# State-space layer on eight cores: a lead-in scan two scans later, slab 1's product by GpSimd, identity made on chip, constants loaded as one tensor

**Trace summary.** How to read it: one execution, slowest core, us unless ns; L and a number is a source line. 1 busy time by engine, 2 the same in 40 slices (tenths; PEclk the granted TensorE clock), 3 DMA queues, 4 the chain that set the end, 5 groups by cost and what they waited for, 6 DMA issues and landing times.

```text
span 642.5 us, 7731 instructions; the slowest of 8 cores (639.8 to 642.5 us)
## 1 busy us (share of the span) xinstructions
PE 436.2 (68%) x1784; PEld 177.7 (28%) x1784; DVE 617.9 (96%) x355; ACT 517.8 (81%) x603; POOL 391.8 (61%) x326
## 2 busy tenths in 40 slices
PE   1574654543657675756697978888796979786864
PEld 1452110100213221224342323333242324232311
DVE  3988999999999999999999999999999999999996
ACT  2867889898999999786778887987787787995872
POOL 2856969699765797896346653725253254855543
PEclk9967765675759779787898998999898998999969
DMA  8899035643383226197315342363536341040006
GB/s 229 209 218 294 10 94 155 204 136 132 98 199 96 82 65 165 53 204 169 83 53 145 98 114 67 92 121 83 99 53 113 60 90 47 18 126 39 1 1 262
DMA packets 33996, 73.51 MB, mean 114 GB/s; under 512 B 11168, under 2 KB 11424, under 8 KB 33952
## 3 DMA queue, kind: packets, MB, share of 16 engines
q1 hardware_dynamic: 27904, 56.11, 27.1%
q0 software_dynamic: 5760, 16.78, 17.2%
q10 hardware_dynamic: 288, 0.14, 0.2%
HBM read 68.82 MB, written 16.78 MB: 133 GB/s over the span
## 4 chain that ended last, share of the span: by engine, by line
DVE 31%; ACT 27%; issue 24%; PE 12%; POOL 2%; DMA 1%; DVEq 1%; ACTq 0%; POOLq 0%
DVE grot L583 29%; ACT abar L726 15%; PE yp L997 4%; PE F L971 2%; PE F L956 2%; ACT sq L761 2%; PE F L980 2%; PE F L925 1%; ACT cos_bf L752 1%; DMA sq<-xin 1%; PE F L913 1%; ACT y_st L747 1%; ACT delta L713 1%; ACT sq L766 1%; DVE vps L534 1%
## 5 line engine op out<-in xcount | busy, mean ns | idle before, releaser
L726 ACT ACTIVATE abar<-delta,nega 128x1024 f32<-128x1024 f32 (+1 forms) x288 | 292.7, 1044 | 55.1 <-DVE grot L583 53.5
L583 DVE TENSOR_TENSOR_SCAN grot<-abar,gcar,vps 128x1024 bf16<-128x1024 f32 (+1 forms) x153 | 293.3, 1992 | 0.9 <-ACT abar L726 0.9
L997 PE MATMUL yp<-grot,dgr 128*128 128x512 bf16 x512 | 184.8, 437 | 160.4 <-DVE grot L583 135.2
L583 DVE TENSOR_TENSOR_SCAN grot<-abar,win,vps 128x1024 bf16<-128x1024 f32 (+1 forms) x122 | 257.9, 2182 | 2.8 <-ACT vps L733 1.8
L997 PEld LDWEIGHTS yp<-grot,dgr 128*128 128x128 bf16 x512 | 44.0, 101 | 273.6 <-issue 252.3
L1185 POOL TENSOR_TENSOR sq<-sq 128x512 f32<-128x512 f32 x32 | 44.9, 1402 | 63.1 <-ACT sq L761 63.1
L925 PE MATMUL F<-xnbf,wd_bf 128*128 128x512 bf16 x240 | 69.8, 418 | 5.1 <-ACT sq L761 3.7
L1165 POOL COPY gcar<-grot 128x2 bf16<-128x2 bf16 x80 | 23.9, 298 | 76.9 <-DVE grot L583 76.9
L956 PE MATMUL F<-cos_bf,xnbf 128*128 128x512 bf16 x176 | 54.4, 439 | 7.3 <-ACT sq L761 5.1
L1193 POOL TENSOR_TENSOR xh<-xh,sq 128x512 f32<-128x512 f32 x24 | 31.8, 1325 | 33.7 <-ACT sq L768 33.3
L956 PE MATMUL F<-sin_bf,xnbf 128*128 128x512 bf16 x176 | 45.1, 379 | 0.0
(11 more groups left out here) (134 smaller groups left out, 614.6 us busy)
## 6 DMA issues: line engine op xcount, KB each, us to landing
dgr<-dgm POOLq DMA_DIRECT2D x16, 512.0 KB, 6.1
xh<-xin SPq DMA_DIRECT2D x32, 256.0 KB, 3.8
out<-xh SPq DMA_DIRECT2D x24, 256.0 KB, 2.6
wo_st<-xin SPq DMA_DIRECT2D x8, 512.0 KB, 10.3
out<-obuf POOLq DMA_DIRECT2D x8, 512.0 KB, 7.7
y_st<-xin SPq DMA_DIRECT2D x6, 512.0 KB, 6.4
obuf<-xin SPq DMA_DIRECT2D x5, 512.0 KB, 12.2
xn<-xkeep SPq DMA_DIRECT2D x10, 256.0 KB, 2.8
```

Source lines behind the costliest of these rows:

```text
L583: e.tensor_tensor_scan(out=grot[:, g + c0:g + c1], data0=abar[:, ab + c0:ab + c1], data1=v, initial=first, op0=ALU.mult, op1=ALU.add).then ...
L726: e.activation(out=abar[:, ab + c0:ab + c1], in_=delta[:, par + c0:par + c1], func=AF.Exp, scale=nega[:, dt * NST + n:dt * NST + n + 1]).t ...
L997: t = e.matmul(yp[:, a:a + 512], dgr[:, (s % 2) * 2048 + n * P:(s % 2) * 2048 + (n + 1) * P], grot[:, g + a:g + a + 512], start=(n == 0), ...
```

**Starting point.**

- time, median of 3 (lowest to highest): 643.69 us (643.3 to 645.43)
- the profiled execution: its time, span of its slowest core: 644.09 us, 642.5 us
- spans of the 8 cores: 639.8 to 642.5 us
- mean granted TensorE clock of each core, share of full speed: 0.852 to 0.868
- VectorE (DVE) busy: 617.9 us, 96%
- ScalarE (ACT) busy: 517.8 us, 81%
- TensorE (PE) busy: 436.2 us, 68%
- GpSimd (POOL) busy: 391.8 us, 61%
- scans of line 583 in the two costliest groups: 293.3 us (153), 257.9 us (122)

**Computes.**

```python
xn = layernorm(x)                       # x: 16384 x 1024, 2048 rows for each core
delta = softplus(xn @ Wd.T + bd)
a_pos = softplus(a_log) + 1e-4          # 1024 x 16
# for each time step t, channel d, state n:
state = exp(-delta * a_pos) * state + delta * b_param * xn
y = state.sum(-1)
attn = y @ Wo.T + bo
real = xn @ cos(theta + theta_noise)
imag = xn @ sin(phi + phi_noise)
out = x + attn + sqrt(real**2 + imag**2)
```

**Patch.** The running sum of the lead-in deltas goes from ahead of scan 16 to ahead of scan 18, and `sum_lead(1)` from behind scan 30 to behind scan 31. Slab 1's v is made by GpSimd (at scan 27) and copied by ScalarE. The identity is made on GpSimd by a memset and a select in place of a load. `a_log` and the bias `bd` come as one tensor on SyncE's queue behind x's third tile, where there were two loads on ScalarE's; the softplus of `a_log` on ScalarE comes behind the first eviction of x, and its last step on VectorE later too.

```diff
-BY_POOL = tuple(range(2, 8)) + tuple(range(9, 16))
+BY_POOL = tuple(range(1, 8)) + tuple(range(9, 16))
...
-LEAD_S = {30: 1, 45: 2, 58: 3, 71: 4, 84: 5, 98: 6, 111: 7}
+LEAD_S = {31: 1, 45: 2, 58: 3, 71: 4, 84: 5, 98: 6, 111: 7}
...
-        idn_s = csts[:, 0:128]
+        idn_s = idn[:]
+        nega = csts[:, 0:128]
...
@@ sync
             e.dma_start(out=p0_x[1], in_=xin[P:2 * P, :]).then_inc(ld_x0[1], 16)
-            for i in range(2, NS0):
+            e.dma_start(out=p0_x[2], in_=xin[2 * P:3 * P, :]).then_inc(ld_x0[2], 16)
+            e.dma_start(out=csts[:], in_=cst).then_inc(ld_cst, 16)
+            for i in range(3, NS0):
                 e.dma_start(out=p0_x[i], in_=xin[i * P:(i + 1) * P, :]).then_inc(ld_x0[i], 16)
@@ vector
             neg_mean(1)
-            e.wait_ge(apos, 2)
-            e.tensor_scalar(out=nega[:], in0=nega[:], scalar1=1e-4, scalar2=-1.0,
-                            op0=ALU.add, op1=ALU.mult).then_inc(na_set, 1)
             stats(2)
             stats(3)
             neg_mean(2)
+            e.wait_ge(apos, 2)
+            e.tensor_scalar(out=nega, in0=nega, scalar1=1e-4, scalar2=-1.0,
+                            op0=ALU.add, op1=ALU.mult).then_inc(na_set, 1)
             stats(4)
...
-                    if u == 1 and n == 0:
+                    if u == 1 and n == 2:
                         e.wait_ge(vwm, 1)
                         e.wait_ge(mk_set, 2)
                         e.tensor_tensor_scan(out=dtw2, data0=msk, data1=dtw2, initial=0.0,
@@ scalar
-            e.dma_start(out=csts[:], in_=cst).then_inc(ld_cst, 16)
-            e.dma_start(out=nega[:], in_=acl).then_inc(ld_acl, 16)
...
             rstd_of(0)
             rstd_of(1)
-            e.wait_ge(ld_acl, 16)
-            e.activation(out=nega[:], in_=nega[:], func=AF.Exp).then_inc(apos, 1)
+            evict_x(0)
+            e.wait_ge(ld_cst, 16)
+            e.activation(out=nega, in_=nega, func=AF.Exp).then_inc(apos, 1)
             e.wait_ge(apos, 1)
-            e.activation(out=nega[:], in_=nega[:], func=AF.Ln, bias=1.0).then_inc(apos, 1)
-            evict_x(0)
+            e.activation(out=nega, in_=nega, func=AF.Ln, bias=1.0).then_inc(apos, 1)
             rstd_of(2)
@@ tensor
-            e.wait_ge(ld_cst, 16)
+            e.wait_ge(id_set, 2)
             transpose_x(0, p0_x[0])
@@ gpsimd
+            e.memset(idn[:], 1.0).then_inc(id_set, 1)
+            e.wait_ge(id_set, 1)
+            e.affine_select(out=idn[:], in_=idn[:], pattern=[[-1, P]], base=0, channel_multiplier=1,
+                            compare_op=ALU.is_equal, fill=0.0).then_inc(id_set, 1)
             load_wd(0)
```

More of the change, by code:

```diff
@@ L152, in _build @@
     cst = din("cst", [P, 136])
-    acl = din("acl", [P, P])
     bor = din("bor", [1, D])
@@ L187, in _build @@
         dt0 = sbuf("dt0", [P, P])
-        nega = sbuf("nega", [P, P])
+        idn = sbuf("idn", [P, P])
         csts = sbuf("csts", [P, 136])
@@ L222, in _build @@
         ld_cst = semaphore("ld_cst")
-        ld_acl = semaphore("ld_acl")
         ld_bo = semaphore("ld_bo")
@@ L240, in _build @@
         ld_f = [semaphore(f"ld_f_{i}") for i in range(4)]
+        id_set = semaphore("id_set")
         cv_set = semaphore("cv_set")
@@ L1323, in _host_prep @@
     b_par = np.asarray(L0_attn_b_param, f)
-    acol = np.ascontiguousarray(
-        a_log.reshape(NDT, P, NST).transpose(1, 0, 2).reshape(P, P))
     cstm = np.zeros((P, 136), f)
-    cstm[:, 0:128] = np.eye(P, dtype=f)
+    cstm[:, 0:128] = a_log.reshape(NDT, P, NST).transpose(1, 0, 2).reshape(P, P)
     cstm[:, 128:136] = np.asarray(L0_attn_bd, f).reshape(NDT, P).T
@@ L1332, in _host_prep @@
     return dict(wds=wds, wot=wot, tht=tht, thn=thn, pht=pht, phn=phn,
-                cst=cstm, acl=acol, dgm=dgm.reshape(D, NST * P),
+                cst=cstm, dgm=dgm.reshape(D, NST * P),
                 bor=np.asarray(L0_attn_bo, f).reshape(1, D))
```

**Estimate beforehand.** VectorE was taken to bound the kernel, busy 617.9 of 642.5 us, mostly with the chain of scans. Terms: 643.7 - 3.6 (slab 1 sooner) - 0.3 (start) = 639.8 us, range 637.8 to 642.3 us.

**After the run.** The edit hardly moved the run time (-0.41%).

The changed kernel takes 641.84 us (median of 7, 640.95 to 642.12) against 643.77 us (median of 7, 643.3 to 645.43) for the kernel before: ratio 0.9959, 95% interval 0.9948 to 0.997, about 1.9 us faster. The forecast was 639.8 us, within 637.8 to 642.3.

What follows compares the result with a forecast made beforehand.

Steps and rivals of the forecast that it cites:

- the term of 3.6 us: At slab 1's first scan on VectorE: it starts at about 78.6 us instead of 82.23, 3.6 us sooner, new wait included.
- The wait ahead of the running sum: VectorE's 2.07 us idle before the lead-in scan: filled with scans once that goes two scans later, 1.6 us back.
- The start: VectorE's 6.8 us wait for x's first tile: two small tensors no longer travel beside it, giving 0.3 us.
- Behind 100 us: The kernel after its first 100 us: nothing there should take the gain back, as VectorE's waits there are small.

**Why the direction was right and the gain half of the forecast.**

**The main cause.** The measured gain, 643.77 to 641.84 us, comes for 1.5 us from the stretch between the start of v's product for slab 0's second half and slab 1's second scan: 29.3 us before, 27.8 us after, on every core. Two changes act there: the running sum of the lead-in deltas goes two scans later, and slab 1's product v = delta * xn goes from VectorE to GpSimd. In the stretch they would have gained 3.4 us, had not slab 1's first scan stood still behind a sum of GpSimd. VectorE reached that scan 3.4 us sooner (23.65 us into the stretch in place of 27.06), and the scan then took 3.87 to 4.28 us where such a scan takes 2.35. With GpSimd's sum held back, and nothing else changed, the scan took 2.35 us and the stretch 25.9 to 26.3 us.

This is shown for the stretch, not for the whole kernel. With that sum held back the kernel took 641.05 us, 0.9956 of the kernel before beside it, and the changed kernel's 0.9959 is not told apart from that: GpSimd then ran late, and from slab 1's second scan to the end 559.4 us passed in place of 557.8. That a kernel without the stall would have reached the forecast 639.8 us was not shown.

The condition was shown too: with v read from PSUM, the scan took 2.35 us beside the same sum, and the stretch was 26.7 to 26.9 us (the kernel: 641.29 us, ratio 0.9961). The Trainium skill's page "SBUF — State Buffer", section "Who interferes with whom", states that a VectorE instruction with two SBUF inputs contends with a GpSimd instruction that reads SBUF. The same page of the Trainium skill, section "Summary: rules for kernel authors", adds that the one issued second is fully blocked until the first has finished. The traces agree: the scan ended 2.1 us behind the end of GpSimd's sum, and GpSimd's carry copy, 0.18 us alone, then lasted 2.18 us, until the scan was done.

**The step that failed** was the term of 3.6 us: that the two moves together let slab 1 begin 3.6 us sooner and that all of this is gained. The scan's start was nearly right, 3.4 us. That the scan would then take its usual time was assumed without a word, although the product's move makes it read both inputs from SBUF where GpSimd works without a pause. The trace of the kernel before had the sign: slab 2's first scan, with v in SBUF, took 2.81 us while a product of GpSimd ran at its start, and the carry copy behind that lasted 2.19 us. And the 2.40 us of VectorE's product, read as the product's price, were half a wait: where nothing collides, it takes 1.22 us. The moved product thus removed 1.2 us of work and a stall of 1.2 us, and set a stall of 1.5 to 1.9 us in their place. The measured time lies near the slow end of the forecast range; the direction held, but the sum of 3.6 and 0.3 us was twice what came.

**The two moves don't add.** With the running sum moved alone, the stretch was 27.1 us; with the product moved alone, 27.5 to 27.6 us; with both, 27.8 us. The stall explains it: once the product is GpSimd's, GpSimd's list sets when slab 1's first scan ends, namely product, carry copy, sum, then 2.1 us. Scans brought forward on VectorE only lengthen the stall. The product's move even costs each core 0.7 us in the stretch.

**Yet the product's move paid, because the slowest of eight cores counts.** With the running sum moved and the product left on VectorE, the start of that product and of a GpSimd sum fall within tenths of a us of each other. In the changed kernel with the product given back, one of eight profiled cores lost that race (product 3.34 us, stretch 29.5 us), and the kernel took 643.01 us (641.38 to 644.9; ratio 0.9979). With the race taken out by holding the sum back it took 641.77 us (640.9 to 642.3; ratio 0.9959). Moving the product to GpSimd took the race out as well (641.84 us, 640.95 to 642.12), at a price that every core pays alike. The spread of the times speaks for the race; the intervals of the ratios just touch. That the same race explains the 643.91 us of the running sum's move alone (640.96 to 645.54) is likely, but not shown: all eight cores of its one profile won it. That kernel also has the start of before, but so has the one with the product's move alone, which has no such race and took 642.03 to 643.59 us.

**The wait ahead of the running sum**, a part of the 3.6 us, was to give back 1.6 of its 2.07 us once the sum goes two scans later. It gave back 1.1 us: scan 16 waited 0.97 us for ScalarE's factor, some 0.5 us more than was read from the end of the activation.

**The start**, forecast at 0.3 us because two small tensors no longer travel beside x's first tile, came out near that in the median core and is not clear of noise: the first tile was used 1.4 us sooner (6.57 to 5.13 us), slab 0's first scan 0.4 to 0.5 us. But that scan's median start lies between 29.4 and 30.3 us in the three profiles with the start of before, and between 29.3 and 29.8 us in the five with the new one. Identity and `a_log` were ready in time. The arrival is not passed on in full, as VectorE then waits 1.6 us for x's fourth tile on the slowest core. Something that was not forecast came with it: VectorE's first product of slab 0 took 1.44 to 1.56 us in place of 0.70 on 5 of the 40 cores profiled with the new start, and on none of the 24 with the old. The slowest core of the changed kernel is one of the five. Its cause was not tested.

**Behind 100 us** nothing was taken back in the changed kernel, as forecast: from slab 1's second scan to the end 557.8 us passed after against 558.0 us before.

**What to carry to other kernels.**

When work moves between VectorE and GpSimd, look at both timelines side by side, and ask of every VectorE instruction with two inputs in SBUF what GpSimd is doing when it starts; a long "busy" time with a normally short GpSimd instruction of equal end beside it is a wait. What ended it here was another order of GpSimd's list, or an input in PSUM; neither made the whole kernel faster by more than the noise, so follow such a gain to the end before counting it. A gain that ends on such a meeting doesn't add to others ahead of it. On several cores, a move that leaves two engines starting within tenths of a us of each other is judged by its worst core: read all cores' timelines and the spread of the times, since one core's trace can show the gain and the median none.

**What the runs showed of the hardware that was not expected.**

- A scan of 1024 columns with both inputs in SBUF took 2.35 us with GpSimd idle and 3.87 to 4.28 us when it started 0.2 to 0.6 us behind the start of a GpSimd sum of 2.34 us. The same scan with one input in PSUM was not slowed.
- The order of two starts, about 0.1 us apart, changed the length of VectorE's product from 1.2 us to 3.34 us.
- All of this counts as busy time: VectorE's total was 617.9 us before and 617.6 us after, though 2.40 us of listed work had left it.
- Holding GpSimd back by 2.4 us soon cost half of what it freed: 0.49 us in a wait for a carry copy and 0.34 us in slab 2's first scan. At the end 0.2 us of 1.8 us were left in the median core.
